# The third and fourth layer on four batches side by side, with the product of silu(up) and gate on GpSimd

## The diff under test

The third and fourth layer no longer pack batches by expert. The layout turns: of a group of four batches, each takes 32 rows of the PSUM output, so that x (32 tokens) is the stationary operand, on 32 of TensorE's columns, and the weights move. Eight groups `q` replace the 14 tiles.

The mixing matrices of all 32 batches come from matmuls (`mix`) of the masked weights with the routing weights, put into the second layer's steps 1 to 4. ScalarE and VectorE copy them out of PSUM, and they go to a DRAM tensor and back to get the layout `wmix`. The identity is added as a ninth matrix, for the residual. Each batch gets its own copy of its expert's weights (32 loads) and biases (32 loads, widened to 32 rows). Half of the weights go to the room that the mixing used (`arena`), the other half to that of the second layer's expert weights. GpSimd masks the mixing weights, adds bias and residual, and forms the product of silu(up) and gate; hidden values are transposed on TensorE (`turn_hidden`). The output is stored in eight pieces.

Left out below: tables of the packing that are no longer needed for the fourth layer, a gather table `tab_3` with the first expert of each batch, `wrow` and `wslot` moved ahead of the second layer's loop, and the removed code of the third and fourth layer, which stands in the listing above.

```diff
+            for r in range(GB):
+                sp.dma_start(lm[r * S:r * S + K2, :], l2w_d[r]).then_inc(in_l2, 16)
+                sp.dma_start(mask[r * S:r * S + K2, :], mask_d[r]).then_inc(in_l2, 16)
             for e in range(E):
                 sp.dma_start(exw[:, e, :], expert_d[e]).then_inc(in_ex[e], 16)
+            sp.dma_start(wide[:], wide_d).then_inc(in_wide, 16)
...
+            for n in range(GB):
+                sp.wait_ge(plane_ready, 2 * (n + 1))
+                for rr in range(2):
+                    r, half = n // 2 * 2 + rr, n % 2
+                    plane = planes[:, (2 * n + rr) * 512:(2 * n + rr + 1) * 512]
+                    t = r * S + half * (S // 2)
+                    sp.dma_start(mix_d[:, t:t + S // 2, :].rearrange("b (j t) o -> j b (t o)", j=GB), plane
+                                 ).then_inc(mix_out, 16)
+                if n % 2:
+                    sp.wait_ge(mix_out, 16 * 2 * (n + 1))
+                    for r in range(n - 1, n + 1):
+                        rows = slice(r * S, (r + 1) * S)
+                        sp.dma_start(wmix[rows, :, :], mix_d[:, rows, :].rearrange("b t o -> t b o")).then_inc(in_mix, 16)
+            regs = registers(sp, "expert3", B // 2)
+            def load_biases(half, e):
+                for n in range(B // 2):
+                    b = half * (B // 2) + n
+                    sp.dma_start(b3[b % GB * S:(b % GB + 1) * S, b // GB, :],
+                                 l3b_d[ds(e[n], 1)].rearrange("o p n -> p (o n)")).then_inc(in_b3, 16)
+            def load_weights(half, e):
+                for n in range(B // 2):
+                    b = half * (B // 2) + n
+                    sp.dma_start(w3(b, 0, W3), l3w_d[ds(e[n], 1)].rearrange("o p n -> p (o n)")
+                                 ).then_inc(in_w3[b // GB], 16)
+            def experts3(half):
+                return load(sp, regs, tab_3[0:1, half * (B // 2):(half + 1) * (B // 2)], EXPERT[0:1] * (B // 2))
+            sp.wait_ge(tab3_ready, 1)
+            sp.wait_ge(mix_done, 2 * GB)
+            sp.wait_ge(in_mix, 16 * GB)
+            e = experts3(0)
+            load_weights(0, e)
+            load_biases(0, e)
+            e = experts3(1)
+            load_biases(1, e)
             for u in range(2):
-                sp.wait_ge(y3_spread[u], GB * LAST3)
-            sp.wait_ge(y3_added, 2 * GB)
-            sp.dma_start(out_d, x4[:, 0:T]).then_inc(out_sent, 16)
-            sp.wait_ge(out_sent, 16)
+                sp.wait_ge(wg_ready[u], N1 // 2)
+                sp.wait_ge(wu_ready[u], N1 // 2)
+                sp.wait_ge(wd_ready[u], N1 // 2)
+            load_weights(1, e)
...
+            pool.wait_ge(in_l2, 16 * 2 * GB)
+            for c in range(CH):
+                cols = slice(c * 512, (c + 1) * 512)
+                nc.gpsimd.tensor_tensor(lm[:, cols], lm[:, cols], mask[:, cols], ALU.mult).then_inc(masked, 1)
...
+            def add_bias_y(q):
+                pool.wait_ge(x3n_ready, q + 1)
+                nc.gpsimd.tensor_tensor(b3[:, q, 2 * I3:], x3n[q % 2][:], b3[:, q, 2 * I3:], ALU.add).then_inc(x3b_ready, 1)
+            def mult3(q):
+                pool.wait_ge(silu_ready, q + 1)
+                pool.wait_ge(ug_ready, q + 1)
+                past(pool, ht_done, max(q - 1, 0))
+                nc.gpsimd.tensor_tensor(h3[q % 2], sl[q % 2], ug[q % 2][:, I3:], ALU.mult).then_inc(h3_ready, 1)
+            add_bias_y(0)
+            add_bias_y(1)
+            for q in range(NG):
+                if q + 2 < NG:
+                    add_bias_y(q + 2)
+                mult3(q)
...
+                if MIX <= i < MIX + GB:
+                    n = i - MIX
+                    act.wait_ge(mix_done, 2 * n + 2)
+                    nc.scalar.copy(planes[:, 2 * n * 512:(2 * n + 1) * 512], pm[0][:]).then_inc(plane_ready, 1)
...
+            def turn(q):
+                act.wait_ge(x3t_done, q + 1)
+                nc.scalar.copy(x3t[:, q * P:(q + 1) * P], pm[q % 2][:, P:2 * P]).then_inc(x3t_ready, 1)
+            def silu(q):
+                act.wait_ge(ug_ready, q + 1)
+                past(act, h3_ready, max(q - 1, 0))
+                nc.scalar.activation(sl[q % 2], ug[q % 2][:, 0:I3], ACT.Silu).then_inc(silu_ready, 1)
+            def turn_hidden(q):
+                act.wait_ge(ht_done, q + 1)
+                past(act, y3_done, max(q - 1, 0))
+                nc.scalar.copy(ht[q % 2], pu[q % 2][:, 0:I3]).then_inc(ht_ready, 1)
+            turn(0)
+            for q in range(NG):
+                if q + 1 < NG:
+                    turn(q + 1)
+                if q:
+                    turn_hidden(q - 1)
+                silu(q)
+            turn_hidden(NG - 1)
...
+            def keep_x3(q):
+                dve.wait_ge(x3_done, q + 1)
+                if q >= 2:
+                    dve.wait_ge(x3t_done, q - 1)
+                    dve.wait_ge(x3b_ready, q - 1)
+                V.tensor_tensor(x3n[q % 2][:], pm[q % 2][:, 0:P], b_mix, ALU.add).then_inc(x3n_ready, 1)
+            def add_bias3(q):
+                dve.wait_ge(ug_done, q + 1)
+                past(dve, h3_ready, max(q - 1, 0))
+                V.tensor_tensor(ug[q % 2], pg[q % 2][:], b3[:, q, 0:2 * I3], ALU.add).then_inc(ug_ready, 1)
+            def finish3(q):
+                dve.wait_ge(y3_done, q + 1)
+                dve.wait_ge(x3b_ready, q + 1)
+                if q >= 2:
+                    dve.wait_ge(out_sent[q % 2], 16 * (q // 2))
+                V.tensor_tensor(x4[q % 2], py[q % 2][:, 0:P], b3[:, q, 2 * I3:], ALU.add).then_inc(x4_ready, 1)
...
+            dve.wait_ge(in_b3, 16 * B)
+            for q in range(NG):
+                add_bias3(q)
+                if q + 2 < NG:
+                    keep_x3(q + 2)
+                if q >= 2:
+                    finish3(q - 2)
+            finish3(NG - 2)
+            finish3(NG - 1)
...
+            def mix(n):
+                if n == 0:
+                    pe.wait_ge(in_small, 16)
+                    pe.wait_ge(masked, CH)
+                    pe.wait_ge(tabs_ready, TABLES)
+                    pe.wait_ge(wslot_ready, 1)
+                else:
+                    pe.wait_ge(plane_ready, 2 * n)
+                for j in range(GB):
+                    for rr in range(2):
+                        r, half = n // 2 * 2 + rr, n % 2
+                        rows = slice(r * S, r * S + K2)
+                        last = mm(pm[rr][j * B:(j + 1) * B, :], sm("cond_mix")[rows, :],
+                                  lm[rows, (half * GB + j) * 512:(half * GB + j + 1) * 512], start=True, stop=True)
+                        if j == GB - 1:
+                            last.then_inc(mix_done, 1)
+            for i in range(LAST1):
                 step(i)
+                if MIX <= i < MIX + GB:
+                    mix(i - MIX)
...
+            def project2(q):
+                if q >= 2:
+                    pe.wait_ge(x3t_ready, q - 1)
+                for j in range(GB):
+                    b = q * GB + j
+                    last = mm(pm[q % 2][j * S:(j + 1) * S, 0:P], x2[:, b * S:(b + 1) * S], wmix[:, b, :],
+                              start=True, stop=True)
+                last.then_inc(x3_done, 1)
+            def turn(q):
+                pe.wait_ge(x3n_ready, q + 1)
+                nc.tensor.transpose(pm[q % 2][:, P:2 * P], x3n[q % 2][:], eye).then_inc(x3t_done, 1)
+            def up_gate3(q):
+                pe.wait_ge(in_w3[q], 16 * GB)
+                pe.wait_ge(x3t_ready, q + 1)
+                past(pe, ug_ready, max(q - 1, 0))
+                for j in range(GB):
+                    b = q * GB + j
+                    last = mm(pg[q % 2][j * S:(j + 1) * S, :], x3t[:, b * S:(b + 1) * S], w3(b, 0, 2 * I3),
+                              start=True, stop=True)
+                last.then_inc(ug_done, 1)
+            def turn_hidden(q):
+                pe.wait_ge(h3_ready, q + 1)
+                past(pe, ht_ready, max(q - 1, 0))
+                for c in range(C3):
+                    last = nc.tensor.transpose(pu[q % 2][:, c * P:(c + 1) * P], h3[q % 2][:, c * P:(c + 1) * P], eye)
+                last.then_inc(ht_done, 1)
+            def down3(q):
+                pe.wait_ge(ht_ready, q + 1)
+                past(pe, x4_ready, max(q - 1, 0))
+                for c in range(C3):
+                    for j in range(GB):
+                        b = q * GB + j
+                        last = mm(py[q % 2][j * S:(j + 1) * S, 0:P], ht[q % 2][:, c * P + j * S:c * P + (j + 1) * S],
+                                  w3(b, 2 * I3 + c * P, P), start=(c == 0), stop=(c == C3 - 1))
+                last.then_inc(y3_done, 1)
+            pe.wait_ge(in_wide, 16)
+            pe.wait_ge(in_mix, 16 * GB)
+            pe.wait_ge(plane_ready, 2 * GB)
             for u in range(2):
                 pe.wait_ge(y_added[u], GB * (N1 // 2))
-            for b in range(QB):
-                cols = slice(b * S, (b + 1) * S)
```

(121 more changed lines are left out.)

314 lines of the change are left out of this document (93 added, 221 removed).

## The program it belongs to

```python
x = x + L0(x, cond)      # dense projection plus 8 low-rank terms weighted by cond
x = x + L1(x, cond)      # shared MLP + the 2 best of 8 expert MLPs (128 -> 512 -> 128, gelu)

# L2: a mixing matrix per batch, summed over 8 masked matrices
masked_w = weight * mask[None, :, :]                    # 8 x 128 x 128
w_bot = einsum('bg,got->bot', y, masked_w)              # 32 x 128 x 128
x = x + einsum('bnt,bot->bno', x, w_bot) + bias

# L3: one expert of 8 per batch (128 -> 256 -> 128)
expert = argmax(cond)
up   = einsum('bsd,bhd->bsh', x, W_up[expert])   + b_up[expert]
gate = einsum('bsd,bhd->bsh', x, W_gate[expert]) + b_gate[expert]
x = x + einsum('bsh,bdh->bsd', silu(up) * gate, W_down[expert]) + b_down[expert]
```

## Baseline

| | |
|---|---|
| median of 3 runs | 135.75 us (135.36 to 137.31) |
| profiled execution, its own time | 135.39 us |
| its span | 133.6 us |
| TensorE busy | 123.7 us (93%) |
| VectorE busy | 93.6 us (70%) |
| ScalarE busy | 77.8 us (58%) |
| GpSimd busy | 40.1 us (30%) |
| moved by DMA | 14.86 MB, mean 111 GB/s |

### Profiler output for the unedited kernel

How to read it: one execution, slowest core, us unless ns; L and a number is a source line. 1 busy time by engine, 2 the same in 40 slices (tenths; PEclk the granted TensorE clock), 3 DMA queues, 4 the chain that set the end, 5 groups by cost and what they waited for, 6 DMA issues and landing times.

```text
span 133.6 us, 3288 instructions
## 1 busy us (share of the span) xinstructions
PE 123.7 (93%) x830; PEld 100.8 (75%) x830; DVE 93.6 (70%) x277; ACT 77.8 (58%) x208; POOL 40.1 (30%) x161
## 2 busy tenths in 40 slices
PE   6999989999699999999999999999999979999940
PEld 5343424336599999999999999998676669999930
DVE  1675999979967776767575867665799647485860
ACT  3519988785637666776676666751600035687760
POOL 4003799259903112311132113200000037730000
PEclk9999999999999999999999999999999999999996
DMA  4999999138999910000000000000000000000003
GB/s 125 308 379 421 429 423 416 74 89 270 300 315 337 315 47 2 0 0 7 0 0 0 7 2 0 0 0 5 2 0 0 0 0 7 0 2 0 0 2 159
DMA packets 4098, 14.86 MB, mean 111 GB/s; under 512 B 464, under 2 KB 624, under 8 KB 4080
## 3 DMA queue, kind: packets, MB, share of 16 engines
q1 hardware_dynamic: 4080, 14.66, 30.0%
HBM read 14.13 MB, written 0.52 MB: 110 GB/s over the span
## 4 chain that ended last, share of the span: by engine, by line
PE 78%; DVE 10%; DMA 3%; issue 2%; DVEq 1%; ACT 1%; SPq 1%; ACTq 0%
PE py L847 15%; PE pu L838 13%; PE pg L832 13%; PE py L897 5%; PE pg L913 5%; PE pu L913 4%; PE py L922 4%; PE pm L897 3%; DMA lead_sb<-lead_dram 3%; PE pg L801 3%; PE pu L804 3%; PE py L811 2%; DVE wt L615 2%; DVE hb L554 2%; PE py L792 1%
## 5 line engine op out<-in xcount | busy, mean ns | idle before, releaser
L378 ACT COPY wt<-expert_sb 128x512 f32 x44 | 26.9, 617 | 16.5 <-PE pu L838 9.0
L311 POOL COPY xg<-x 128x32 f32 x88 | 14.4, 209 | 41.6 <-PE pu L838 37.8
L847 PE MATMUL py<-hb,wt 128*128 128x128 f32 x176 | 23.4, 276 | 0.4 <-DVE hb L622 0.4
L832 PE MATMUL pg<-xg,wt 128*128 128x128 f32 x176 | 23.3, 275 | 0.2 <-DVE wt L615 0.2
L838 PE MATMUL pu<-xg,wt 128*128 128x128 f32 x176 | 23.3, 275 | 0.0
L622 DVE TENSOR_TENSOR hb<-pu,gl 128x512 f32<-128x512 f32 x22 | 15.1, 692 | 10.2 <-PE pu L838 9.8
L832 PEld LDWEIGHTS pg<-xg,wt 128*128 128x128 f32 x176 | 21.4, 192 | 1.0 <-issue 1.0
L847 PEld LDWEIGHTS py<-hb,wt 128*128 128x128 f32 x176 | 21.4, 192 | 0.7 <-DVE hb L622 0.6
L637 DVE SCALAR_TENSOR_TENSOR x<-py,wslot,x 128x32 f32 x88 | 16.1, 244 | 8.1 <-PE py L847 8.0
L838 PEld LDWEIGHTS pu<-xg,wt 128*128 128x128 f32 x176 | 21.4, 192 | 0.0
L358 ACT ACTIVATE terms<-mw,small_sb 128x128 f32<-128x128 f32 x48 | 14.9, 390 | 3.7 <-DVE mw L541 3.1
(11 more groups left out here) (111 smaller groups left out, 145.5 us busy)
## 6 DMA issues: line engine op xcount, KB each, us to landing
expert_sb<-expert_dram SPq DMA_DIRECT2D x8, 768.0 KB, 12.4
l3w_sb<-l3w_dram SPq DMA_DIRECT2D x14, 386.5 KB, 4.1
shared_sb<-shared_dram SPq DMA_DIRECT2D x1, 768.0 KB, 7.0
l2w_sb<-l2w_dram SPq DMA_DIRECT2D x1, 576.0 KB, 5.4
out_dram<-x SPq DMA_DIRECT2D x1, 512.0 KB, 2.9
lead_sb<-lead_dram SPq DMA_DIRECT2D x1, 384.0 KB, 4.1
lead_sb<-lead_dram SPq DMA_DIRECT2D x1, 320.0 KB, 3.0
small_sb<-small_dram SPq DMA_DIRECT2D x1, 145.0 KB, 4.4
```

The costliest lines, as they stand in the source:

```text
L311: nc.gpsimd.tensor_copy(xg[u][:, j * S:(j + 1) * S], x1[:, ds(offs[u * GB + j], S)]).then_inc(xg_ready[u], 1)
L378: return nc.scalar.copy(wt[u][:, lo:lo + I1], exw[:, ds(e, 1), lo:lo + I1].rearrange("p o n -> p (o n)"))
L832: last = mm(pg[u][:, c * TT:(c + 1) * TT], wt[u][:, c * P:(c + 1) * P], xg[u][:], start=True, stop=True)
L847: last = mm(py[u][:, 0:TT], wt[u][:, 2 * I1 + c * P:2 * I1 + (c + 1) * P], hb[u][:, c * TT:(c + 1) * TT], start=(c == 0), stop=(c == C1 - 1))
```

## On the chip

New time over old: 1.2227, so slower.

| | before | after |
|---|---|---|
| median | 135.92 us (135.36 to 137.31) | 166.72 us (165.87 to 169.94) |
| profiled execution, its own time | 135.39 us | 165.87 us |
| its span | 133.6 us | 164.1 us |
| TensorE busy | 123.7 us (93%) | 123.6 us (75%) |
| moved by DMA | 14.86 MB | 29.34 MB |

The kernel became slower: ratio 1.2227, 95% interval 1.2102 to 1.2351, without the execution of 169.94 us, which fell in a slower state. TensorE is busy for as many microseconds as before, and has 30 us more of idle time.

What follows compares the result with a forecast made beforehand. Transfers in series were to decide: last mixing step at 70 us, through DRAM by 88, 46 us of loads to 134, then about 5 us of work and a 2.9 us store make 142 us; range 129 to 154.

Steps and rivals of the forecast that it cites:

- The fourth mixing step ends near 62 + 8 = 70 us: In the second layer: the last mixing matrices are computed near 70 us, before their way through DRAM.
- 8 to 12 us: TensorE cost of the mixing matmuls: 17 us if column tiles overlap twofold, 8 if fourfold; 8 to 12 taken.
- 2 + 4 + 12 us: Behind the last mixing step: PSUM copies 2 us, DRAM write 4, read in 512 B pieces 12, ending at 88 us.
- 15.2 MB need 46 us: Fourth layer's weight and bias loads, behind the mixing matrices' return, at some 330 GB/s; last weights land at 134 us.
- forecast 115: Fourth layer's biases complete only at 88 + 19 + 8 = 115 us, so TensorE waits from about 103.
- Behind them 5 us and the store, 8 us together: After the last weights: one group's matmuls through down projection, about 5 us, and the 2.9 us store, ending at 142 us.
- The strongest way to the other side: 128 us: Loads at the experts' 425 GB/s (36 us), round trip 8 us less, fourfold overlap: 124 us, held by TensorE's tail to about 128.
- Does 32-column work overlap?: No row showed 32-column tiles running side by side on TensorE; without overlap TensorE alone would pass 150 us.

## Afterwards

### Why the prediction was wrong

Forecast were 142 us and a range of 129 to 154; measured were 166.7. The direction held, and so did the mechanism, that transfers in series behind the mixing matrices set the end; four terms of the sum were too small. In the profiled execution, whose span was 164.1 us, the fourth mixing step ended 11.5 us later than forecast, the way through DRAM took 2.9 more, the loads 1.6 and the work behind them 6.1; the last 2.6 us are those between the span and the median.

**Main cause of the outcome.** Every batch now loads its own weights and biases (15.2 MB, where the kernel before moved 14 x 386.5 KB, 5.5 MB and not the 5.4 of the prediction), and these loads could start only when the mixing matrices had been computed, written to DRAM and read back (102.4 us); they then ran until about 150 us, while the second layer was done at 113. TensorE's work for the last two layers did shrink: 22.8 us busy with the mixing left out, and some 4.5 for the mixing matmuls, against 35.0 before. With the mixing and its way through DRAM left out, the biases loaded early and a buffer for every output piece, the kernel took 121.3 us, 14.5 less than before; but that kernel multiplies by zeros in the third layer, where the kernel before does its whole mixing. Of the variants that compute the full result none was faster than the kernel before (135.9 us); the best took 153.5. Step by step from the changed kernel:

| removed, one on top of the other | median us | difference |
|---|---|---|
| (the changed kernel) | 166.7 | |
| biases queued between the two halves of the weights | 158.0 | -8.7 |
| reuse of an output buffer behind its store | 153.5 | -4.5 |
| the mixing matrices' way through DRAM | 141.0 | -12.5 |
| loads, masking, matmuls and copies of the mixing | 121.3 | -19.8 |

The shares belong to this order, since each wait hides part of the next. The last two rows leave out work that the result needs. The last step is made of two: the second layer starts at 32.9 us, not 41.9, and takes 59.3 us, not 69.7. The whole loss is not one of transfers alone, then: as long as the DRAM way is there the transfers set the end, and an earlier start of the second layer brought nothing (160.3 against 158.0 us; the layer ended 2.6 us earlier and the mixing matrices came 2.7 us later). Once it is gone, start and waits of the mixing set it; which of the two is worth how much was not tested apart.

**"The fourth mixing step ends near 62 + 8 = 70 us."** This term, the time at which the last mixing matrices are computed, is the step that failed most. It ended at 81.5 us. I had taken the second layer's start from the kernel before. The mixing weights have to be loaded and masked ahead of it in the same queues that the second layer needs: eight loads of 9 partitions, the last of which landed at 30.7 us, and then 10.2 us of masking on GpSimd in front of its first gather. The second layer so started 10.7 us later (41.8 against 31.1 us), for which the prediction has no term; without the loads, the masking and the mixing it started at 32.9 us. The page of the kernel before had what was needed for the masking: a product of 128x512 on GpSimd near 1 us, eight of them, ahead of the gather in program order.

The Trainium skill, page "DMA: Bandwidth & Descriptors", section "Rules for kernel authors", asks for 128 partitions and at least 1 MiB per transfer for full bandwidth. The trace agrees on the partitions: from 12 to 31 us the narrow loads and the expert weights between them moved 107 GB/s, and in a run that put the narrow loads behind the expert weights they moved 54 to 85 GB/s almost alone, where loads of 768 KB to 128 partitions moved 416 GB/s in the kernel before (12 to 24 us). On the size it does not, as those 768 KB are below 1 MiB.

**The mixing costs "8 to 12 us" on TensorE.** Near the truth by chance: the matmuls took four times 1.1 us, with eight tiles at once and not two to four, and yet the second layer became about 10 us longer. ScalarE copies the result and loads registers ahead of a gelu that TensorE's next product waits for, 4.2 us in all; without the transfers of the mixing matrices beside it these waits came to 1.8 us. The rest goes with the lower clock at the start of the layer (a mean of 0.96 up to 81.6 us).

**The way through DRAM, "2 + 4 + 12 us".** Measured from the end of the last mixing matmuls: 4 us for the copies, 9.3 for the write, 6.7 for the read. The sum was right to 3 us and its parts were not: the write was the slow one, and the 12 us for the read, an estimate that no row gave, were nearly twice too long.

**"15.2 MB need 46 us."** Right in the total, from 102.4 us to about 150, and in part by luck: the weights moved at about 400 GB/s and not 330, the biases at 235 to 245. The biases were complete at 134 us, forecast 115: everything began 14 us later, and their 32 loads took 18 us to issue, where I had counted 8 for their bytes. TensorE stood still for them from 120.1 to 134 us; with the bias loads issued early the kernel took 158.0 us, 8.7 less.

**"Behind them 5 us and the store, 8 us together."** It took 14 us. The store of the first piece, 64 KB, completed 11 us after its issue, at 152.2 us, as it stood behind the weights in the queue; VectorE waited for its buffer and TensorE for VectorE, so the work of the last groups was then still to be done. It ran at a mean granted clock of 0.68 (153.5 to 164.1 us). With a buffer for each output piece, on top of the early biases, the kernel took 153.5 us, 4.5 less. The clock had cost time before as well: after 13.9 idle us it was 0.50 (the 1.2 GHz level) from 134 to 139.5 us, where a group's 8 instructions took 1.94 us, not 1.07.

**"The strongest way to the other side: 128 us."** It counted on the loads at the experts' rate. They did reach 407 GB/s between 140 and 148 us, but with the start where it was that could not help.

**Does 32-column work overlap?** Left between twofold and fourfold. It is nearly fourfold: four tiles take 1.07 us, one full-width product 1.02 us.

### What to carry to other kernels

Follow a new load back to the last thing that must be finished before its destination is free, and that thing back in turn; here the end hung on four things in series (narrow loads, masking, mixing, a way through DRAM), each short beside the whole. A step put into another stage costs less by its own matmuls than by what it pushes back in the in-order queues of the engines that serve it: 1.1 us of matmuls made the second layer some 2.5 us longer each time, the lower clock at its start included. And a small store behind large loads in one queue comes late, so let nothing on the path wait for its buffer.

### What the runs showed of the hardware

- Four 32-column tiles of float32 run at the same time: 8 instructions of 512 columns in 1.07 us, near the time of 2 full-width ones (1.02 us). With two row groups, 16 in 1.09 us.
- Loads that reach 9 partitions at 16 KB each moved 54 to 85 GB/s almost alone, with the DMA engines 40 to 60% busy. With loads to 128 partitions between them both together moved 107 GB/s at a share of 0.99, and those other loads, of 768 KB, took 27.5 us to land instead of 12.4.
- A load of table entries into ScalarE's registers took 0.70 to 0.71 us in the kernel before and without the way through DRAM, and up to 1.9 to 4.0 us in the five kernels in which mixing matrices were written to DRAM during the second layer.
- Loads of 3,072 bytes per partition ran at about 400 GB/s when issued 0.6 to 0.8 us apart from registers loaded beforehand (slices at 397 to 411), in the run with early biases, against 270 to 337 for nearly the same rows in the kernel before, where a loop issued them 1.2 us apart.
- While the 32 bias loads of 80 KB ran, the rate was 235 to 245 GB/s with the DMA engines over 90% busy, and they held the queue's issue for 18 us.
- The write of the mixing matrices, 256 KB per transfer, took 9.3 us from issue to completion for the last pair, the read back of 512 KB pieces only 6.7 us. Why the write is slower was not tested.
